# Projecting B and C of a Mamba2-style block as plain float32 matmuls instead of three-term split matmuls

## The chip, the cores and the metric

The kernel runs on the 8 cores of one Trainium2 chip, in one launch. No core talks to another: each computes one half sequence (128 tokens) of the output, and needs the 128 tokens before them too. The metric is the device time of the slowest core, in microseconds (us). TensorE (PE in the profile) does matmuls, and its weight loads are listed apart as PEld; VectorE is DVE, ScalarE is ACT, GpSimd is POOL, and SyncE (SP) only issues DMAs here.

## The reference, cut to what matters

Input x is (4, 256, 512). The layer norm of x goes to a state-space block and, in parallel, to a ternary feed-forward block; the result is x + mixer * silu(ffn).

```python
xn = layernorm(x)
zxbcdt = xn @ in_proj_w.T            # gate 8192 | x 8192 | B 1024 | C 1024 | dt 128
xBC = silu(conv4(x|B|C) + conv_b)    # causal, depthwise, 4 taps
dt = softplus(dt + dt_bias); A = -exp(A_log)
# chunked scan over 128 heads of 64 channels, 8 groups sharing one B and C (128 states each):
#   Y = ((C B^T) * decay) (x dt)  +  D x        , decay = exp of cumulated A dt
y = rmsnorm_by_group(Y * silu(gate)) * norm_w
mixer = y @ out_proj_w.T
ffn = (silu(xn @ gate_w.T) * (xn @ up_w.T)) @ down_w.T     # ternary weights times scales
out = x + mixer * silu(ffn)
```

## The kernel before

Each core holds the normalised x transposed, 512 channels as 4 blocks of 128 partitions by T = 256 tokens (128 earlier ones, 128 of its own). All float32 weights are multiplied in three terms of a faster format (float32r): weight and x are each split into a high part and a remainder, and PE adds hi*hi, hi*lo and lo*hi.

The weights come as 105 items of 128x1024 float32 (512 KB): one for dt, then for each of the 16 units of 512 channels two "x" items, two gate items ("g") and two output items ("o"), and for each of the 8 groups (two units) one "bc" item with the group's B and C. An item goes through five steps: SP issues its DMA into one of NRAW = 7 raw slots (`weights`, L255); ACT copies it to float32r, its high part (`high`, L394); POOL subtracts to get the remainder (`low`, L312; the first four items are done by DVE, L599); PE multiplies (`project`, `gate`, `put_out`). High and low parts have NSPLIT = 8 slots each. SP may refill a raw slot when the remainder of the item in it is done, seven items earlier, and does all this in one fixed order, so that a wait of SP holds back every DMA behind it. `wait_hi` and `wait_lo` (L207, L210) count the items split so far.

PE runs 16 steps. Step s projects the x channels of unit s, finishes the scan and the gate of unit s-1, puts out unit s-2, and does a piece of the feed-forward. An even step also starts with B and C of its group, into the bank `p_bc`: four matmuls' worth of 256 columns for B and 132 for C, times three terms, 24 matmuls. Two steps, one even and one odd, are called a pair here: 13 items, four x, four g, four o and one bc. Every engine's order is written out by hand. In an even step ACT does, in order, the output's high part, the first conv tap of B and C, the conv's silu, and the first items of the next step; in an odd step it starts with conv and output work, then makes the bc item's high part ahead of the first x item's, and at its end it computes the exponents of the decays for the next group from rows that SP loads (`decay_rows`, 1024 KB, L264). POOL also issues the feed-forward's weight loads (L329).

The projection's weight operand, in one line of each kind: L894 `for m, (w, a) in enumerate(((hi, xh), (hi, xl), (lo, xh)))`.

Of the kernel before, what the change touches and what calls it, by code (L numbers as in the profile page):

```python
# [82 lines left out]
            if (kind != "dt" and s == {"bc": 2 * u, "x": u, "g": u + 1, "o": u + 2}[kind])]  # L83


def lo_by_vector(n):

    return n < 4


def lo_count(n):

    return sum(lo_by_vector(m) == lo_by_vector(n) for m in range(n + 1))


def block_of(u, p):
# [10 lines left out]
def build(nc, x_in, w_items, prev_flag, conv_w, conv_b, dt_bias, a_log, d_in, norm_w,  # L107
          gate_t, up_t, down_t, gate_s, up_s, down_s, out):
    with ExitStack() as keep:
        def sb(name, shape, dt=F32):  # L110
            return keep.enter_context(nc.sbuf_tensor(name, shape, dt))
# [4 lines left out]
        def sem(name):  # L116
            return keep.enter_context(nc.semaphore(name))
# [14 lines left out]
        stats, mv = sb("stats", [P, 2, 6]), sb("mean_var", [P, 2, 2])  # L132
        var_eps, rstd = sb("var_eps", [P, 2]), sb("rstd", [P, 2])
        xh, xl = sb("xn_hi", [P, KH, T], F32R), sb("xn_lo", [P, KH, T], F32R)

        dt_t, ez = sb("dt_by_head", [P, T]), sb("ez", [P, T])
        dt, adt = sb("dt", [P, 2, NH]), sb("a_dt", [P, 2, NH])
# [39 lines left out]
        stat_done, var_ready, rstd_done, xn_done = (  # L177
            sem(n) for n in ("stat_done", "var_ready", "rstd_done", "xn_done"))
        tr_done, hi_done, lo_done = sem("xn_transposed"), sem("xn_hi_done"), sem("xn_lo_done")
        z_mm, z_done, soft, ea_done, dtt_done = (  # L180
            sem(n) for n in ("z_mm", "z_done", "softplus_steps", "exp_a_done", "dt_by_head_done"))
        dt_tr, dt_done, adt_done, sums_mm, rows_done, rows_stored, cum_done, esuf_done, ecum_done, dprev_done = (
# [22 lines left out]
        rest_done, total_done, stored = sem("rest_done"), sem("total_done"), sem("out_stored")  # L205

        def wait_hi(engine, n):  # L207
            engine.wait_ge(w_hi_done, n + 1)
# [43 lines left out]
        with nc.Block() as block:  # L252
            @block.sync
            def _(sp):
                def weights(n):  # L255

                    if n >= NRAW:
                        wait_lo(sp, n - NRAW)
                    sp.dma_start(raw[n % NRAW][:, 0:width(n)], w_items[n, :, 0:width(n)]).then_inc(w_in[n % NRAW], 16)  # L259

                def decay_rows(g):

                    after(sp, yo_mm, 2 * (g - 1))
                    sp.dma_start(flat(lm[g % 2]), cum_dram[g * HPG:(g + 1) * HPG, :].rearrange("h t -> (h t)")  # L264
                                 .partition_broadcast(P)).then_inc(cum_in[g % 2], 16)

                def ffn_scale(f):
                    after(sp, f_free, f - 1)
                    row = (gate_s, up_s)[f % 2][f // 2 * FC:(f // 2 + 1) * FC]
                    sp.dma_start(scale_row[f % 2][:, :], row.partition_broadcast(P)).then_inc(scale_in[f % 2], 16)  # L270

                sp.dma_start(x[:, 0, :], x_in[0:OWN, :]).then_inc(x_loaded[0], 16)
                sp.dma_start(x[:, 1, :], x_in[OWN:T, :]).then_inc(x_loaded[1], 16)
                weights(0)
                for n in step_items(0):
                    weights(n)
                ffn_scale(0)
                ffn_scale(1)

                ahead = step_items(1)  # L280
                for n in ahead[0:6]:
                    weights(n)
                sp.wait_ge(rows_stored, 16)
                decay_rows(0)
                for s in range(1, UNITS):
                    ahead = step_items(s + 1)
                    if s % 2 == 0:
                        for n in ahead[0:6]:
                            weights(n)
                        if 2 <= s - FFN_FROM + 1 < FPROJ:  # L290
                            ffn_scale(s - FFN_FROM + 1)
                    else:
                        for n in ahead[0:6]:
                            weights(n)
                        if 2 <= s - FFN_FROM + 1 < FPROJ:
                            ffn_scale(s - FFN_FROM + 1)
                        if (s + 1) // 2 < G:
                            decay_rows((s + 1) // 2)
                        for n in ahead[6:7]:
                            weights(n)  # L300

                ahead = step_items(UNITS + 1)
                for n in ahead[0:2]:
                    weights(n)

                sp.wait_ge(total_done, 1)
                sp.dma_start(out, oacc[:, :]).then_inc(stored, 16)
                sp.wait_ge(stored, 16)

            @block.gpsimd  # L310
            def _(pool):
                def low(n):  # L312
                    if lo_by_vector(n):
                        return
                    wait_hi(pool, n)
                    cs = slice(0, width(n))
                    pool.tensor_tensor(wlo[n % NSPLIT][:, cs], raw[n % NRAW][:, cs],  # L317
                                       whi[n % NSPLIT][:, cs].bitcast(F32), ALU.subtract).then_inc(lo_pool, 1)

                def ffn_load(w):  # L320

# [71 lines left out]
            def _(act):  # L393
                def high(n):  # L394

                    act.wait_ge(w_in[n % NRAW], 16 * (n // NRAW + 1))
                    if n >= NSPLIT:
                        kind, u, p = ITEMS[n - NSPLIT]
                        act.wait_ge(*{"dt": (z_mm, 1), "bc": (x_mm, BLOCKS * u + 1), "x": (x_mm, block_of(u, p) + 1),
                                      "g": (g_mm, 2 * u + p + 1), "o": (out_mm, 2 * u + p + 1)}[kind])  # L400
                    cs = slice(0, width(n))
                    act.activation(whi[n % NSPLIT][:, cs], raw[n % NRAW][:, cs], ACT.Copy).then_inc(w_hi_done, 1)  # L402

                def first_tap(m):

# [191 lines left out]
            @block.vector  # L597
            def _(dve):
                def low(n):  # L599
                    if not lo_by_vector(n):  # L600
                        return
                    wait_hi(dve, n)
                    cs = slice(0, width(n))
                    dve.tensor_tensor(wlo[n % NSPLIT][:, cs], raw[n % NRAW][:, cs],
                                      whi[n % NSPLIT][:, cs].bitcast(F32), ALU.subtract).then_inc(lo_dve, 1)

                def conv(m):

# [260 lines left out]
            def _(pe):  # L869
                def item(kind, u, p):  # L870

                    n = AT[kind, u, p]
                    wait_hi(pe, n)
                    wait_lo(pe, n)
                    return whi[n % NSPLIT], wlo[n % NSPLIT]

                def project(kind, u, p):

                    hi, lo = item(kind, u, p)
                    if kind == "bc":  # L880
                        bank = pbc
                        after(pe, f_free, 2 * u - FFN_FROM)
                        after(pe, gram_done, u)
                    else:
                        bank = px[p]
                        if u == 0:
                            pe.wait_ge(lo_done, 2)
                        else:
                            pe.wait_ge(taps, 6 * (block_of(u - 1, p) + 1))
                    for t in range(2):  # L890
                        n = CHALO if kind == "bc" and t else T
                        for k in range(KH):
                            ks = slice((t * KH + k) * P, (t * KH + k + 1) * P)
                            for m, (w, a) in enumerate(((hi, xh), (hi, xl), (lo, xh))):  # L894
                                last = pe.matmul(bank[:, t * T:t * T + n], w[:, ks], a[:, k, T - n:T],  # L895
                                                 start=k == 0 and m == 0, stop=k == KH - 1 and m == 2)
                        if t == 1:
                            last.then_inc(x_mm, 1)
# [137 lines left out]


                a = 0
                project("bc", a // 2, 0)
                dt_transposes()  # L1040
                decay_sums()
                project("x", a, 0)
                project("x", a, 1)
                for s in range(1, UNITS):
                    a, b, c = s, s - 1, s - 2
                    if s % 2 == 0:
                        project("bc", a // 2, 0)
                        project("x", a, 0)
                        y_transposes(c)
                        gate(b)  # L1050
                        project("x", a, 1)
# [4 lines left out]
                        ffn(s - FFN_FROM)  # L1056
                        from_own(b)
                    else:
                        project("x", a, 0)
                        project("x", a, 1)  # L1060
                        if c >= 0:
                            y_transposes(c)
                        gram(b // 2)
# [100 lines left out]
```

## Time and profile before

| | before |
|---|---|
| median of 3 runs | 362.23 us (360.78 to 362.67) |
| profiled execution | 361.93 us; slowest core's span 360.4 us |
| spans of the 8 cores | 349.5 to 360.4 us |
| PE, PEld busy | 313.0 us (87%), 274.6 us (76%) |
| ACT, POOL, DVE busy | 276.0 (77%), 266.3 (74%), 256.5 us (71%) |
| DMA | 77.97 MB, mean 216 GB/s |
| chain that ended last | DMA 25%, ACT 22%, PE 20%, issue 14%, POOL 8%, DVE 6% |

The 1.5 us between time and span lie around the first and last instruction. Busy times of PE are those of pipelined matmuls, so they overlap; what one matmul costs the stream is the distance of two starts. The main part, from 58 to 330 us, is seven pairs of steps; before it lies the loading of x and the first weights, behind it the last unit. The columns of each kind of view are told with the first group of rows that comes from it.

### The profile page before, as it was taken

What the parts mean: (1) busy time and instruction counts of PE and PEld (TensorE: products, weight loads), DVE (VectorE), ACT (ScalarE), POOL (GpSimd) and SP (SyncE); (2) the same over time, 40 slices, a digit from 0 to 9 for tenths busy, and PEclk for the clock granted to TensorE, in tenths of its full rate; (3) what the DMA queues carried; (4) which work ended last, traced back from release to release, by engine and by line L of the source; (5) the groups of instructions that cost most, each with busy time, mean ns of one, the idle gap of its engine ahead of it and who ended that gap; (6) DMA issues with size and microseconds to landing.
All of it is one profiled execution on the core that took longest, in us unless ns stands there. A gap on an engine that the chain in (4) does not pass through costs nothing.

```text
span 360.4 us, 7142 instructions; the slowest of 8 cores (349.5 to 360.4 us)
## 1 busy us (share of the span) xinstructions
PE 313.0 (87%) x1990; PEld 274.6 (76%) x1990; DVE 256.5 (71%) x517; ACT 276.0 (77%) x508; POOL 266.3 (74%) x133
## 2 busy tenths in 40 slices
PE   0538599899999999999989989998999899986764
PEld 0539598788897979898878879896989688874643
DVE  2442849396948887597939797778776995879663
ACT  0524899997869895998499898879888997975320
POOL 2003609996898969896998799986999499949500
PEclk9997699999999999999999999999999999999697
DMA  4986797699979998899999865986497748740000
GB/s 92 279 112 243 211 296 254 193 275 287 222 270 274 357 181 297 236 247 262 252 295 314 258 241 176 321 232 244 150 280 253 261 171 238 226 120 2 1 1 29
DMA packets 20918, 77.97 MB, mean 216 GB/s; under 512 B 2832, under 2 KB 4368, under 8 KB 19472
## 3 DMA queue, kind: packets, MB, share of 16 engines
q1 hardware_dynamic: 17856, 65.81, 61.0%
q0 software_dynamic: 1728, 11.01, 10.4%
q10 hardware_dynamic: 1296, 0.70, 1.4%
q8 instruction: 17, 0.28, 0.3%
q14 instruction: 21, 0.17, 0.2%
HBM read 77.18 MB, written 0.33 MB: 215 GB/s over the span
## 4 chain that ended last, share of the span: by engine, by line
DMA 25%; ACT 22%; PE 20%; issue 14%; POOL 8%; DVE 6%; SPq 3%; ACTq 1%; DVEq 0%; POOLq 0%
DMA w_raw<-in_w_items 24%; ACT w_hi L402 8%; POOL w_lo L317 8%; PE p_x L895 6%; PE p_o L926 4%; PE p_g L912 3%; ACT decay L444 3%; PE p_y_own L976 2%; SPq L259 2%; ACT y_hi L429 2%; DVE x_conv L615 2%; PE p_bc L895 2%; ACT decay L450 2%; ACT L421 1%; PE p_t L940 1%
## 5 line engine op out<-in xcount | busy, mean ns | idle before, releaser
L317 POOL TENSOR_TENSOR w_lo<-w_raw,w_hi 128x1024 fp32r<-128x1024 f32 x101 | 253.5, 2539 | 68.0 <-ACT w_hi L402 67.8
L402 ACT ACTIVATE w_hi<-w_raw 128x1024 fp32r<-128x1024 f32 (+1 forms) x105 | 107.0, 1053 | 26.9 <-DMA w_raw<-in_w_items 26.9
L615 DVE SCALAR_TENSOR_TENSOR x_conv<-p_x,conv_cols,x_conv 128x255 f32<-128x255 f32 (+2 forms) x192 | 77.6, 472 | 15.3 <-ACT x_conv L413 14.9
L895 PE MATMUL p_x<-xn_hi,w_hi 128*128 128x256 f32 x256 | 75.4, 294 | 4.0 <-DVE x_conv L615 4.0
L895 PE MATMUL p_x<-xn_lo,w_hi 128*128 128x256 f32 x256 | 74.1, 290 | 0.0
L895 PE MATMUL p_x<-xn_hi,w_lo 128*128 128x256 f32 x256 | 74.0, 289 | 0.0
L895 PEld LDWEIGHTS p_x<-xn_hi,w_hi 128*128 128x128 f32 x256 | 50.9, 199 | 4.4 <-issue 4.2
L895 PEld LDWEIGHTS p_x<-xn_lo,w_hi 128*128 128x128 f32 x256 | 50.9, 199 | 0.3
L895 PEld LDWEIGHTS p_x<-xn_hi,w_lo 128*128 128x128 f32 x256 | 50.7, 198 | 0.0
L679 DVE SCALAR_TENSOR_TENSOR y_lo<-p_t,norm_w_cols,y_hi 128x128 fp32r<-128x128 f32 x64 | 18.0, 344 | 32.6 <-ACT y_hi L429 32.6
L444 ACT ACTIVATE decay<-decay,cum 128x128 f32<-128x128 f32 x128 | 38.3, 391 | 1.7 <-DMA decay<-cum_rows_dram 1.7
L630 DVE TENSOR_TENSOR decay<-decay,gram_own 128x1024 f32<-128x1024 f32 x16 | 38.5, 2406 | 0.0
L976 PEld LDWEIGHTS p_y_own<-x_dt_own,decay 128*128 128x128 f32 x256 | 30.3, 192 | 10.0 <-issue 9.7
L429 ACT ACTIVATE y_hi<-p_t,norm_w_cols 128x128 fp32r<-128x128 f32 x64 | 18.1, 365 | 25.2 <-PE p_t L947 25.2
L413 ACT ACTIVATE x_conv<-p_x,conv_bias,conv_cols 128x256 f32<-128x256 f32 x64 | 32.4, 561 | 4.2 <-PE p_x L895 4.1
L976 PE MATMUL p_y_own<-x_dt_own,decay 128*128 128x64 f32 x256 | 31.0, 274 | 2.5 <-DVE x_dt_own L641 1.7
L926 PE MATMUL p_o<-w_hi,y_hi 128*128 128x512 f32 x64 | 27.0, 422 | 2.9 <-DVE y_lo L679 2.9
L912 PE MATMUL p_g<-w_hi,xn_hi 128*128 128x512 f32 x64 | 27.5, 430 | 1.5 <-POOL w_lo L317 1.5
L940 PE MATMUL p_t<-ident,x_conv 128*128 128x128 f32 x128 | 19.6, 276 | 8.2 <-DVE x_dt_prev L636 3.9
L912 PE MATMUL p_g<-w_lo,xn_hi 128*128 128x512 f32 x64 | 25.8, 403 | 0.0
L926 PE MATMUL p_o<-w_lo,y_hi 128*128 128x512 f32 x64 | 25.8, 403 | 0.0
L912 PE MATMUL p_g<-w_hi,xn_lo 128*128 128x512 f32 x64 | 25.7, 402 | 0.0
(125 smaller groups left out, 583.6 us busy)
## 6 DMA issues: line engine op xcount, KB each, us to landing
w_raw<-in_w_items SPq DMA_DIRECT2D x104, 512.0 KB, 7.1
decay<-cum_rows_dram SPq DMA_DIRECT2D x8, 1024.0 KB, 11.4
ffn_w<-in_gate_t POOLq DMA_DIRECT2D x4, 896.0 KB, 12.3
ffn_w<-in_up_t POOLq DMA_DIRECT2D x4, 896.0 KB, 9.1
ffn_w<-in_down_t POOLq DMA_DIRECT2D x3, 1024.0 KB, 10.0
ffn_scale<-in_gate_s SPq DMA_DIRECT2D x4, 224.0 KB, 11.1
ffn_scale<-in_up_s SPq DMA_DIRECT2D x4, 224.0 KB, 11.1
x_tok<-in_x SPq DMA_DIRECT2D x2, 256.0 KB, 4.4
```

The lines of the kernel that those rows point to most:

```text
L317: pool.tensor_tensor(wlo[n % NSPLIT][:, cs], raw[n % NRAW][:, cs], whi[n % NSPLIT][:, cs].bitcast(F32), ALU.subtract).then_inc(lo_pool, 1)
L402: act.activation(whi[n % NSPLIT][:, cs], raw[n % NRAW][:, cs], ACT.Copy).then_inc(w_hi_done, 1)
L413: act.activation(dst, src, ACT.Identity, scale=cw[:, col, TAPS - 1:TAPS], bias=cb[:, col:col + 1]).then_inc(tap0, 1)
L429: last = act.activation(yh[:, t, :], pt[:, t * P:(t + 1) * P], ACT.Copy, scale=nw[:, at:at + 1])
L444: last = act.activation(lm[g % 2][:, h, :], lm[g % 2][:, h, :], ACT.Relu, bias=cum[:, at:at + 1], scale=-1.0)
L615: dve.scalar_tensor_tensor(dst[:, s:], src[:, 0:n - s], cw[:, col, TAPS - 1 - s:TAPS - s], dst[:, s:], ALU.mult, ALU.add).then_inc(taps, 1)
L630: dve.tensor_tensor(part, part, gm[:, :].unsqueeze(1).broadcast_to([P, HPU, OWN]), ALU.mult).then_inc(m_done, 1)
L895: last = pe.matmul(bank[:, t * T:t * T + n], w[:, ks], a[:, k, T - n:T], start=k == 0 and m == 0, stop=k == KH - 1 and m == 2)
L912: last = pe.matmul(pg[:, :], a[:, k, own], w[:, ws], start=k == 0 and m == 0, stop=k == KH - 1 and m == 2)
L926: last = pe.matmul(po[:, :], a[:, t, :], w[:, ws], start=u % 2 == 0 and t == 0 and m == 0, stop=u % 2 == 1 and t == UT - 1 and m == 2)
L940: last = pe.transpose(pt[:, t * P:(t + 1) * P], xc[u % 2][:, t, tokens], ident[:, :])
L976: last = pe.matmul(pyo[:, hs], lm[u // 2 % 2][:, u % 2 * HPU + h, :], xso[:, hs], start=True, stop=True)
```

## The change

B and C are no longer split. PE multiplies the bc item straight from its raw slot, as float32, with a float32 copy of the normalised x (`xn_full`), one matmul in place of three. ACT and POOL skip the bc items; the places in the 8 slots of high and low parts are counted over the other 97 items. SP now may refill the raw slot of a bc item only when PE has multiplied it. DVE makes the float32 copy at the start, two 128x512 copies out of PSUM.

```diff
+def is_split(n):
+    return ITEMS[n][0] != "bc"
+SPLIT = [n for n in range(NITEMS) if is_split(n)]
+PLACE = {n: i for i, n in enumerate(SPLIT)}
...
             def _(sp):
                 def weights(n):
-                    if n >= NRAW:
+                    if n >= NRAW and is_split(n - NRAW):
                         wait_lo(sp, n - NRAW)
+                    elif n >= NRAW:
+                        sp.wait_ge(x_mm, BLOCKS * ITEMS[n - NRAW][1] + 1)
...
             def _(pool):
                 def low(n):
-                    if lo_by_vector(n):
+                    if lo_by_vector(n) or not is_split(n):
                         return
...
             def _(act):
                 def high(n):
+                    if not is_split(n):
+                        return
...
+                for c in range(2):
+                    cs = slice(c * P, (c + 1) * P)
+                    dve.tensor_copy(xf[:, :, cs], px[c][:, :].rearrange("p (k t) -> p k t", k=KH)).then_inc(full_done, 1)
...
+                def project_bc(g):
+                    at = AT["bc", g, 0]
+                    pe.wait_ge(w_in[at % NRAW], 16 * (at // NRAW + 1))
+                    if g == 0:
+                        pe.wait_ge(full_done, 2)
+                    after(pe, f_free, 2 * g - FFN_FROM)
+                    after(pe, gram_done, g)
                     for t in range(2):
+                        n = CHALO if t else T
+                        for k in range(KH):
+                            ks = slice((t * KH + k) * P, (t * KH + k + 1) * P)
+                            last = pe.matmul(pbc[:, t * T:t * T + n], raw[at % NRAW][:, ks], xf[:, k, T - n:T],
+                                             start=k == 0, stop=k == KH - 1)
+                    last.then_inc(x_mm, 1)
```

SP's DMAs at the end of the loads for an even step and the start of those for the odd step behind it, before (`w_raw6` gets the even step's last item, `w_raw0` the odd step's first; `w_lo_by_gpsimd` is POOL's count of remainders):

```order
L270 DMA ffn_scale1<-in_up_s 128x448 [waits ffn_bank_read]
L264 DMA decay0<-cum_rows_dram 128x2048 [waits y_own_mm]
L259 DMA w_raw6<-in_w_items 128x1024 [waits w_lo_by_gpsimd]
L259 DMA w_raw0<-in_w_items 128x1024 [waits w_lo_by_gpsimd]
L259 DMA w_raw1<-in_w_items 128x1024 [waits w_lo_by_gpsimd]
L259 DMA w_raw2<-in_w_items 128x1024 [waits w_lo_by_gpsimd]
```

And in the changed kernel (`x_mm` is PE's count of finished projections):

```order
L283 DMA ffn_scale1<-in_up_s 128x448 [waits ffn_bank_read]
L277 DMA decay0<-cum_rows_dram 128x2048 [waits y_own_mm]
L272 DMA w_raw6<-in_w_items 128x1024 [waits w_lo_by_gpsimd]
L272 DMA w_raw0<-in_w_items 128x1024 [waits x_mm]
L272 DMA w_raw1<-in_w_items 128x1024 [waits w_lo_by_gpsimd]
L272 DMA w_raw2<-in_w_items 128x1024 [waits w_lo_by_gpsimd]
```

The order of the DMAs is the same; the odd step's first item, into the slot that held B and C, now waits for PE, and the items behind it wait with it.

ACT in an odd step, before (`w_in0` and so on are the arrivals of raw slots; the first `w_hi` row is the bc item):

```order
L421 ACTIVATE x_conv<-x_conv 128x512 [waits taps]
L455 ACTIVATE square,sum_squares<-y 128x512 [waits y_done,squares_done]
L402 ACTIVATE w_hi<-w_raw 128x1024 [waits w_in0,out_mm]
L413 ACTIVATE x_conv<-p_x,conv_bias,conv_cols 128x256 [waits x_mm,x_transposed]
L413 ACTIVATE x_conv<-p_x,conv_bias,conv_cols 128x256
L402 ACTIVATE w_hi<-w_raw 128x1024 [waits w_in1,out_mm]
L402 ACTIVATE w_hi<-w_raw 128x1024 [waits w_in2,x_mm]
```

And in the changed kernel:

```order
L436 ACTIVATE x_conv<-x_conv 128x512 [waits taps]
L470 ACTIVATE square,sum_squares<-y 128x512 [waits y_done,squares_done]
L428 ACTIVATE x_conv<-p_x,conv_bias,conv_cols 128x256 [waits x_mm,x_transposed]
L428 ACTIVATE x_conv<-p_x,conv_bias,conv_cols 128x256
L417 ACTIVATE w_hi<-w_raw 128x1024 [waits w_in1,out_mm]
L417 ACTIVATE w_hi<-w_raw 128x1024 [waits w_in2,out_mm]
```

The copy of the bc item is gone, and what stood behind it moves up by one place; POOL's order loses the same item.

## Rows read from the trace of the kernel before

**Rows 1.** Timeline of POOL, core 4: start us, us, engine, line, what.
```profile
135.72 0.57 POOL L341 TENSOR_TENSOR y_rstd<-y_var_eps,minus_half 128x1 f32<-128x1 f32 x1
174.57 0.56 POOL L341 TENSOR_TENSOR y_rstd<-y_var_eps,minus_half 128x1 f32<-128x1 f32 x1
190.50 14.18 POOL L317 TENSOR_TENSOR w_lo<-w_raw,w_hi 128x1024 fp32r<-128x1024 f32 x6 [1.46 <-ACT w_hi L402]
```

**Rows 2.** Timeline of POOL, core 7.
```profile
126.46 0.57 POOL L341 TENSOR_TENSOR y_rstd<-y_var_eps,minus_half 128x1 f32<-128x1 f32 x1
164.58 0.56 POOL L341 TENSOR_TENSOR y_rstd<-y_var_eps,minus_half 128x1 f32<-128x1 f32 x1
```

**Rows 3.** Waits of PE, 58 to 330 us: who for whom, us, times, longest.
```profile
PE p_t L940 <- ACT x_conv L421: 3.6, 9, 0.8
PE p_t L940 <- DVE x_dt_prev L636: 2.9, 4, 1.0
PE p_g L912 <- POOL w_lo L317: 1.5, 2, 0.8
PE p_y_own L976 <- DVE x_dt_own L641: 0.9, 2, 0.4
```

**Rows 4.** Chain of waits, 160 to 200 us: start us, us, what.
```profile
165.64 14.16 DMA w_raw<-in_w_items
187.97 0.53 ACT x_conv L421
188.74 0.62 PE p_t L940 x4
192.63 0.86 PE p_y_prev L966 x2
```

**Rows 5.** Timeline of ACT, core 4.
```profile
169.53 2.94 ACT L402 ACTIVATE w_hi<-w_raw 128x1024 fp32r<-128x1024 f32 x3
179.94 1.06 ACT L402 ACTIVATE w_hi<-w_raw 128x1024 fp32r<-128x1024 f32 x1 [4.54 <-DMA w_raw<-in_w_items]
189.28 1.07 ACT L402 ACTIVATE w_hi<-w_raw 128x1024 fp32r<-128x1024 f32 x1
```

**Rows 6.** Timeline of PE, core 4.
```profile
163.77 0.39 PE L955 MATMUL p_bc<-bc_conv 128*128 128x128 f32 x2
163.99 0.39 PE L956 MATMUL p_bc<-bc_conv 128*128 128x128 f32 x2
175.64 0.36 PE L895 MATMUL p_bc<-xn_hi,w_hi 128*128 128x256 f32 x1
177.16 0.23 PE L895 MATMUL p_bc<-xn_hi,w_hi 128*128 128x132 f32 x1
178.45 0.33 PE L895 MATMUL p_x<-xn_hi,w_hi 128*128 128x256 f32 x1
```

**Rows 7.** Groups by line and shape: busy us, mean ns of one, idle before.
```profile
L966 PE MATMUL p_y_prev<-x_dt_prev,gram_prev 128*128 128x512 f32 x32 | 16.4, 593 | 0.0
L317 POOL TENSOR_TENSOR w_lo<-w_raw,w_hi 128x1024 fp32r<-128x1024 f32 x101 | 253.5, 2539 | 68.0 <-ACT w_hi L402 67.8
L402 ACT ACTIVATE w_hi<-w_raw 128x1024 fp32r<-128x1024 f32 x104 | 106.3, 1057 | 26.9 <-DMA w_raw<-in_w_items 26.9
L727 DVE COPY ffn_y<-p_bc 128x512 f32<-128x512 f32 x1 | 0.7, 682 | 0.0
```

**Rows 8.** Timelines of DVE and POOL, core 4.
```profile
18.12 1.22 DVE L604 TENSOR_TENSOR w_lo<-w_raw,w_hi 128x1024 fp32r<-128x1024 f32 x1 [1.85 <-ACT w_hi L402]
53.34 1.22 DVE L630 TENSOR_TENSOR decay<-decay,gram_own 128x1024 f32<-128x1024 f32 x1
168.88 5.74 POOL L317 TENSOR_TENSOR w_lo<-w_raw,w_hi 128x1024 fp32r<-128x1024 f32 x2 [3.30 <-ACT w_hi L402]
169.00 3.38 DVE L630 TENSOR_TENSOR decay<-decay,gram_own 128x1024 f32<-128x1024 f32 x1
```

**Rows 9.** DMAs of the weight items: time from issue to landing.
```profile
DMA to landing us min/median/max: 3.1/7.1/23.3
```

More of the change, by code:

```diff
@@ L91, in lo_count @@
 def lo_count(n):
-    return sum(lo_by_vector(m) == lo_by_vector(n) for m in range(n + 1))
+    return sum(lo_by_vector(m) == lo_by_vector(n) for m in SPLIT if m <= n)
 def block_of(u, p):
@@ L394, in high @@
                 def high(n):
+                    if not is_split(n):
+                        return
                     act.wait_ge(w_in[n % NRAW], 16 * (n // NRAW + 1))
-                    if n >= NSPLIT:
-                        kind, u, p = ITEMS[n - NSPLIT]
-                        act.wait_ge(*{"dt": (z_mm, 1), "bc": (x_mm, BLOCKS * u + 1), "x": (x_mm, block_of(u, p) + 1),
+                    if PLACE[n] >= NSPLIT:
+                        kind, u, p = ITEMS[SPLIT[PLACE[n] - NSPLIT]]
+                        act.wait_ge(*{"dt": (z_mm, 1), "x": (x_mm, block_of(u, p) + 1),
                                       "g": (g_mm, 2 * u + p + 1), "o": (out_mm, 2 * u + p + 1)}[kind])
                     cs = slice(0, width(n))
-                    act.activation(whi[n % NSPLIT][:, cs], raw[n % NRAW][:, cs], ACT.Copy).then_inc(w_hi_done, 1)
+                    act.activation(whi[PLACE[n] % NSPLIT][:, cs], raw[n % NRAW][:, cs], ACT.Copy).then_inc(w_hi_done, 1)
                 def first_tap(m):
@@ L599, in low @@
                 def low(n):
-                    if not lo_by_vector(n):
+                    if not lo_by_vector(n) or not is_split(n):
                         return
@@ L874, in item, with project @@
                     wait_lo(pe, n)
[L875 to L883, printed above, removed]
-                    else:
[L885 to L889, printed above, removed]
+                    return whi[PLACE[n] % NSPLIT], wlo[PLACE[n] % NSPLIT]
+                def project_bc(g):
[5 more added lines that the diff above has]
+                    after(pe, gram_done, g)
+                    for t in range(2):
+                        n = CHALO if t else T
[4 more added lines that the diff above has]
+                    last.then_inc(x_mm, 1)
+                def project(u, p):
+                    hi, lo = item("x", u, p)
+                    bank = px[p]
+                    if u == 0:
+                        pe.wait_ge(lo_done, 2)
+                        pe.wait_ge(full_done, 2)
+                    else:
+                        pe.wait_ge(taps, 6 * (block_of(u - 1, p) + 1))
                     for t in range(2):
-                        n = CHALO if kind == "bc" and t else T
                         for k in range(KH):
@@ L894, in project @@
                             for m, (w, a) in enumerate(((hi, xh), (hi, xl), (lo, xh))):
-                                last = pe.matmul(bank[:, t * T:t * T + n], w[:, ks], a[:, k, T - n:T],
+                                last = pe.matmul(bank[:, t * T:(t + 1) * T], w[:, ks], a[:, k, :],
                                                  start=k == 0 and m == 0, stop=k == KH - 1 and m == 2)
@@ L1038, in _ @@
                 a = 0
-                project("bc", a // 2, 0)
+                project_bc(a // 2)
                 dt_transposes()
                 decay_sums()
-                project("x", a, 0)
-                project("x", a, 1)
+                project(a, 0)
+                project(a, 1)
                 for s in range(1, UNITS):
```

22 lines of the change are left out of this document (12 added, 10 removed).

## The prediction

> **What bounds the kernel now.** I read the timelines first for a period, then PE's waits, then the chain. One pair of steps takes 38.85 us on the slowest core, the distance of POOL's two marks at 135.72 and 174.57 [rows 1]; on the fastest core it takes 38.12 us [rows 2]. So some 0.7 us of each pair of the slowest core come from what differs between cores, and the rest is common to all.
>
> Of PE's time from 58 to 330 us little is left to win: its four largest waits sum to 8.9 us, 3.6 of them on conv outputs by ACT, 2.9 and 0.9 on DVE, and only 1.5 on the remainders by POOL [rows 3]. PE is therefore close to being the bound by itself; ACT and POOL, which the change relieves most, wait more than they are waited for.
>
> The chain shows a second circle of nearly the same length. An even step's last item is issued at 165.64 and lands 14.16 us later; that releases ACT's copy at 179.94, after 4.54 us of waiting; ACT then works without a gap to the odd step's first copy at 189.28; POOL makes six remainders from 190.50 for 14.18 us, to 204.68, and that frees the slot for the same item of the next pair [rows 1, 4, 5]. From 165.64 to 204.68 is 39.0 us, the period. PE feels the circle at one place: the conv output at 187.97 releases PE at 188.74 [rows 4], one of the nine waits of the first line of [rows 3]. The bc item's copy and remainder are not on this circle: they are done in the odd step, at 168.88, while the item of the circle is still in flight [rows 8].
>
> **The change part by part.**
>
> PE, projections. 24 matmuls of B and C run from 175.64 to 178.45, 2.81 us: 1.52 us for the twelve of 256 columns, 1.29 us for the twelve of 132 [rows 6], that is 0.127 and 0.108 us each. A plain float32 matmul is recorded as two (32 records for the 16 of line 966 [rows 7]). The trace has none of 256 columns, so from both sides: a 512-column one takes 0.86 us [rows 4], a 128-column one 0.22 us [rows 6]. The four of 132 columns I take at the 128-column row, 0.22 us. The four of 256 columns lie between 0.22 and 0.86; 0.43, which is half the one and twice the other, is my value. Then 4 x 0.43 + 4 x 0.22 = 2.60 us, and with about 0.06 us of handing over 2.66: 0.15 us less per group. Seven of the eight groups lie on PE's path; the first has idle PE time behind it. Sum: -1.0 us. The ends: all eight at 0.22 give 1.76 us (-7 us over seven groups); the 256-column ones at 0.86 give 4.32 us (+11 us).
>
> Here a rule speaks against the change. The Trainium skill (FP8 and Floating Point Precision, TensorE Precision Notes) says that true FP32 takes four passes through the array. The rows agree in cost for wide matmuls, and four passes against three terms would be a loss. But at 132 columns a term costs almost what it does at 256, 0.108 against 0.127 us, so there three terms lose more than their columns. The rule as a rival stands below.
>
> ACT and POOL. Per pair one copy of 1.06 us and one remainder of 2.54 us go [rows 7], 8.5 and, for the seven that POOL did, 17.8 us over the run. Most of it turns into longer waits. Where it reaches PE:
> (a) The first gates. POOL's remainders are late there once, 1.5 us in two waits [rows 3]. POOL's first item of that batch goes, and the next starts one ACT operation later than the removed one did: about 2.54 - 1.06 = 1.5 us earlier. With a little left of the second wait I take -1.2 us.
> (b) The circle of the first half. ACT enters it one copy earlier, 1.06 us. Behind that, POOL reaches its feed-forward loads and the next remainders some 2 to 3 us earlier in the odd step, so DMAs start earlier and the queue that holds the item of the circle for 14.16 us is shorter. I do not see how much of it the DMA engines can use: between 0 and the 0.7 us per pair by which core 7 is faster, over three pairs 0 to 2.1 us. PE cannot gain more than its waits there. I take -1.2 us in all; ends -0.2 and -2.5.
>
> DVE. Line 630 takes 1.22 us when it runs alone, 3.38 us when it starts at 169.00, 0.12 us after POOL's remainder of the bc item at 168.88 [rows 8]. Without that item POOL starts only behind ACT's first x copy, which moves from 169.53 to 168.5 [rows 5] and ends at 169.5: DVE starts first, and gets back 2.1 us in each odd step. The Trainium skill (SBUF, Who interferes with whom) says the same: a VectorE instruction with two SBUF inputs and a GpSimd instruction that reads SBUF block each other whole, and the first to start goes first. By that rule line 630 stays near 1.2 to 1.6 us in odd steps. PE waits for what stands behind it, x_dt_own, only 0.9 us in two waits [rows 3], of which a part is plain handing over: -0.5 us.
>
> DVE, start. Two float32 copies at 0.68 us [rows 7] stand where one remainder of 1.22 us went; DVE waits 1.85 us before its next remainder [rows 8], which hides them. Uncovered they would cost 0.14 us. Cost 0.
>
> SP. The slot of the bc item was free when its remainder was done, the first of the two of 168.88 to 174.62, so near 171.5 [rows 8]; now it is free when PE has multiplied it, near 178.4 [rows 6]. Behind it wait the odd step's first three items in SP's order. ACT needs the first at 189.28, 10.9 us later [rows 5]. The item of the circle lands at 179.80 [rows 4], so the queue is full until then and the late ones lose nearly nothing; a median DMA lands in 7.1 us [rows 9]. Cost 0, with 3 to 4 us to spare.
>
> Sum: -1.0 - 1.2 - 1.2 - 0.5 = -3.9 us; I take 0.4 us off, since (a) and (b) share the same start: -3.5. Against the profiled 361.93 us this is 358.4; that execution lies 0.3 us under the median of its runs, so 358.7 us. Without PE's unknown ends the range is 356 to 361.
>
> **Rivals.**
>
> One, no change: the first half stays bound by the DMA queue, so (b) gives nothing and (a) is lost in the circle again. Left are -1.0 and -0.5: 360.7 us. For it: the slowest core's excess over core 7 is waiting for DMAs [rows 1, 2]. Against: ACT's earlier entry.
>
> Two, slower: SP's new wait. If the odd step's first item lands more than 10.9 us after PE's release, ACT stands still in front of it, and every conv tap and gate behind it in its order is late. With the 14.16 us of the item of the circle it would be 3.3 us per pair; three pairs of the full queue give +9.9, less the 3.5: 368.6 us. For it: three loads now leave SP at once, next to POOL's feed-forward loads. Against: they join a queue that is draining.
>
> Three, slower: passes. If time went by passes, four for three, a group would cost 3.75 us, +0.94, over seven groups +6.6 in place of -1.0: 366.3 us. That is where the rule on passes leads; the 128-column row of 0.22 us is against it at 132 columns.
>
> Four, more: DVE's 2.1 us and ACT's 1.06 us per pair also clear the conv and x_dt waits. The 8.9 us of [rows 3] and PE's 1.0 would all go: 352.3 us.
>
> **How the numbers follow.** Forecast 358.7 us, chance 0.52; rival one 0.27, two 0.10, three 0.05, four 0.06. A measurement of this kernel tells about 0.5% from no change, 1.8 us: faster is below 360.4, slower above 364.0. The forecast lies below 360.4 in nine of ten, rival one in one of four: 0.47 + 0.07 + 0.06 = 0.60 faster, 0.15 slower, 0.25 same. The range takes in the forecast, rival one and part of four and two: 354.5 to 363.0.
>
> **What would show it.** In the profile after: the B and C projection lasts 2.6 to 2.7 us with 16 records; line 630 is short in odd steps; POOL no longer holds PE at the first gates; SP's waits name PE's x_mm once per pair, with no new wait of ACT for its first item in even steps; ACT's 4.54 us wait shrinks. A pair near 38.1 us on the slowest core would be the forecast, 38.6 rival one. Wrong it would be with 256-column matmuls away from 0.43 us, or with ACT waiting at the first item.

## The result: 369.2 us, slower than before

The changed kernel takes 369.23 us (median of four runs, 367.84 to 371.26), the kernel before 361.5 us on the same chip: a ratio of 1.022, interval 1.0176 to 1.0263. The forecast was 358.7 us and its range ended at 363.0. Some executions of any of these kernels are a few per cent longer, at a lower granted clock on some cores; the medians and ratios here leave such executions out. The profiled execution took 370.04 us, with 368.5 us of span on core 1.

| | before | after |
|---|---|---|
| spans of the 8 cores | 349.5 to 360.4 us | 342.2 to 368.5 us |
| PE, ACT, POOL, DVE busy (slowest core) | 313.0, 276.0, 266.3, 256.5 us | 318.1, 269.3, 245.6, 249.5 us |
| DMA | 77.97 MB, 216 GB/s | 77.96 MB, 212 GB/s |

The cores have parted. These are the spans and granted clocks of the changed kernel:

```profile
core 0: 351.3 us, clock 0.965
core 1: 368.5 us, clock 0.940
core 2: 360.0 us, clock 0.962
core 3: 342.2 us, clock 0.978
core 4: 343.0 us, clock 0.978
core 5: 364.3 us, clock 0.952
core 6: 367.4 us, clock 0.953
core 7: 347.0 us, clock 0.973
```

Cores 3, 4 and 7 are faster than any was before, cores 1, 5 and 6 slower than all were. They have parted two by two: in each of the four executions, and for each of the neighbours 0 and 1, 2 and 3, 4 and 5, 6 and 7, one core is 11.0 to 25.7 us ahead of the other (1.9 to 9.6 us in the kernel before). In three of the four pairs of neighbours it is not always the same one. Through what neighbours act on each other is not shown by any run here. The metric is the slowest. Where its time goes is read from POOL's marks, as in [rows 1]; first core 1 after, then core 4 before.

```profile
94.40 0.56 POOL L354 TENSOR_TENSOR y_rstd<-y_var_eps,minus_half 128x1 f32<-128x1 f32 x1
134.48 1.56 POOL L354 TENSOR_TENSOR y_rstd<-y_var_eps,minus_half 128x1 f32<-128x1 f32 x1
177.84 1.55 POOL L354 TENSOR_TENSOR y_rstd<-y_var_eps,minus_half 128x1 f32<-128x1 f32 x1
221.84 0.56 POOL L354 TENSOR_TENSOR y_rstd<-y_var_eps,minus_half 128x1 f32<-128x1 f32 x1
...
297.38 0.56 POOL L354 TENSOR_TENSOR y_rstd<-y_var_eps,minus_half 128x1 f32<-128x1 f32 x1
```

```profile
96.88 0.56 POOL L341 TENSOR_TENSOR y_rstd<-y_var_eps,minus_half 128x1 f32<-128x1 f32 x1
...
213.70 0.56 POOL L341 TENSOR_TENSOR y_rstd<-y_var_eps,minus_half 128x1 f32<-128x1 f32 x1
...
290.30 0.56 POOL L341 TENSOR_TENSOR y_rstd<-y_var_eps,minus_half 128x1 f32<-128x1 f32 x1
```

Three pairs of the first half now take 40.1, 43.4 and 44.0 us, 127.4 in all against 116.8: +10.6 us. The two pairs behind them take 75.5 against 76.6: -1.1. The first mark comes 2.5 us sooner, and from the last mark shown to the end it is 71.1 against 70.1 us. The sum, +8.1 us, is the difference of the spans. So the loss lies in the three pairs in which two of the feed-forward's weight loads start per pair (behind them it is one); the start and the two pairs behind gained, and the end lost 1.0 us.

**What SP does there.** SP's waits on core 1 over the whole run, and ACT's and PE's in the main part (60 to 330 and 94 to 262 us): who for whom, us, times, longest.

```profile
SPq L222 <- POOL w_lo L330: 121.3, 61, 4.5
SPq L271 <- PE p_bc L907: 116.1, 7, 18.6
```

```profile
ACT w_hi L417 <- DMA w_raw<-in_w_items: 19.9, 12, 3.7
```

```profile
PE p_t L969 <- DVE y_lo L694: 10.8, 3, 3.9
```

SP stands for PE once per pair, 116.1 / 7 = 16.6 us each time, and while it stands it issues nothing. In all SP does not stand much longer than before; what is new is that it does so in one piece. From 94 to 230 us it stands 70.3 us for PE on core 1, at the longest 18.6, and 52.3 for POOL; on core 4 before:

```profile
SPq L211 <- POOL w_lo L317: 112.5, 45, 5.4
```

The windows of core 1 show the queue running dry (us, busy times of PE, PEld, DVE, ACT and POOL, granted clock, DMA share, GB/s):

```profile
168.50:174.50 6.00, 2.15 (x11) 1.56 (x10) 4.14 (x14) 5.97 (x14) 0.00 (x0) 0.94 1.03 417
174.50:180.50 6.00, 6.00 (x26) 5.22 (x25) 5.22 (x6) 5.67 (x7) 5.01 (x3) 0.78 0.51 150
180.50:186.10 5.60, 5.60 (x37) 4.84 (x36) 5.60 (x10) 5.31 (x16) 5.60 (x3) 1.00 0.00 0
186.10:192.00 5.90, 5.90 (x41) 5.45 (x41) 2.74 (x8) 3.24 (x11) 5.88 (x4) 1.00 0.81 239
192.00:198.00 6.00, 6.00 (x42) 5.49 (x41) 4.25 (x13) 4.72 (x8) 4.25 (x4) 1.00 1.03 281
198.00:204.00 6.00, 5.92 (x39) 4.92 (x38) 5.65 (x13) 1.76 (x4) 6.00 (x3) 1.00 1.01 392
```

From 180.5 to 186.1 not a byte moves; then the DMA engines fill up, and ACT is busy 3.2 of 5.9 and later 1.8 of 6.0 us. PE had stood in the first of these windows (2.15 of 6 us), and its granted clock falls to 0.78 in the next and is 1.00 again behind it. PE does nothing from 170.5 to 172.5 us and works 0.48 us in the next two; then come two at half of the clock, the lower of its two levels (1.2 of 2.4 GHz):

```profile
174.50:176.50 2.00, 2.00 (x8) 1.83 (x7) 1.22 (x2) 2.00 (x3) 1.01 (x1) 0.50 1.22 363
```

The chain of waits on the same core joins the pieces:

```profile
146.23 15.84 DMA w_raw<-in_w_items
...
183.50 2.70 PE p_bc L907 x16
186.26 0.33 SPq L272
186.68 0.38 SPq L272
187.15 0.38 SPq L272
187.63 0.38 SPq L272
188.10 15.73 DMA w_raw<-in_w_items
```

The timelines of SP, POOL and ACT put the instructions to it:

```profile
186.26 2.30 SPq L272 DMA_DIRECT2D w_raw<-in_w_items  x5
```

```profile
187.35 0.59 POOL L342 DMA_DIRECT2D ffn_w<-in_up_t  x1
```

```profile
200.47 1.07 ACT L417 ACTIVATE w_hi<-w_raw 128x1024 fp32r<-128x1024 f32 x1 [1.80 <-DMA w_raw<-in_w_items]
203.97 1.06 ACT L417 ACTIVATE w_hi<-w_raw 128x1024 fp32r<-128x1024 f32 x1 [2.43 <-DMA w_raw<-in_w_items]
```

PE's B and C release the slot; SP issues in 2.3 us the five loads that had piled up behind it, and POOL's feed-forward load (896 KB) starts in the middle. The first three of the five land 3.9, 5.7 and 7.3 us after their issue, in good time; the fourth and fifth, issued behind POOL's load, take 12.7 and 15.7 us, and ACT stands 1.80 and 2.43 us for them, the second time until 203.9. Then ACT's taps and the outputs behind them are late, PE waits (3.9 us at the longest), and with PE the next B and C, that is SP's next release. That closes a circle of 41.9 us, from the load of 146.23 to that of 188.10, where the old one had 39.0.

On core 4 of the same execution SP stands as well (100.3 us in 7 waits) and its queue runs dry as well, but the first five pairs take 37.1 to 37.8 us, and ACT stands only 4.7 us for loads, 1.4 at the longest. Its windows, POOL's next feed-forward load, and the fourth load of its burst, with the us from issue to landing at the end:

```profile
163.50:167.00 3.50, 3.50 (x25) 3.29 (x25) 3.22 (x5) 3.13 (x9) 3.50 (x2) 1.00 0.00 0
167.20:173.00 5.80, 5.80 (x40) 5.31 (x40) 1.84 (x8) 5.80 (x19) 5.78 (x4) 1.00 0.96 299
```

```profile
168.92 0.59 POOL L342 DMA_DIRECT2D ffn_w<-in_up_t  x1
```

```profile
w_raw<-in_w_items SPq DMA_DIRECT2D x1, 512.0 KB, 8.7
```

Here four loads had piled up, not five; POOL's load starts behind all four, and they land after 4.0 to 8.7 us. A fifth, issued beside POOL's, takes 10.0 us. Core 1 has a like case at the start of its fourth pair, where one feed-forward load per pair is left: its queue is dry for longer than in the windows above, and the pair takes 38.4 us.

```profile
221.80:229.20 7.40, 7.40 (x50) 6.49 (x49) 6.39 (x9) 7.40 (x19) 7.40 (x5) 1.00 0.00 0
```

So an empty queue by itself costs little; it costs where the burst behind it and the feed-forward's loads come at once. That core 1's engines, full from 192 to 198 us, move 281 GB/s where they moved 417 before, may come from what the neighbour loads; no run here separates that.

### The profile page after: what moved, and what is told of

Its sections match the earlier page's. It is cut to its first block, busy times and chain, and to the rows that moved or that the text cites. A ratio compares the mean times of both kernels' runs of the same rounds, so it can differ in the third digit from the quotient of the medians.

```text
span 368.5 us, 6971 instructions; the slowest of 8 cores (342.2 to 368.5 us)
## 1 busy us (share of the span) xinstructions
PE 318.1 (86%) x1926; PEld 279.6 (76%) x1926; DVE 249.5 (68%) x518; ACT 269.3 (73%) x500; POOL 245.6 (67%) x126
## 2 busy tenths in 40 slices
DMA packets 20917, 77.96 MB, mean 212 GB/s; under 512 B 2832, under 2 KB 4368, under 8 KB 19472
## 4 chain that ended last, share of the span: by engine, by line
DMA 26%; ACT 23%; PE 22%; issue 13%; DVE 7%; SPq 4%; POOL 3%; ACTq 1%; DVEq 0%; POOLq 0%
DMA w_raw<-in_w_items 24%; ACT w_hi L417 7%; PE p_o L955 5%; PE p_x L924 3%; ACT x_conv L428 3%; POOL w_lo L330 3%; PE p_bc L907 3%; PE p_g L941 3%; DVE x_conv L630 3%; SPq L272 3%; PE p_y_own L1005 2%; ACT decay L459 2%; ACT L465 2%; PE p_t L969 2%; DMA decay<-cum_rows_dram 2%
## 5 line engine op out<-in xcount | busy, mean ns | idle before, releaser
L330 POOL TENSOR_TENSOR w_lo<-w_raw,w_hi 128x1024 fp32r<-128x1024 f32 x94 | 230.7, 2478 | 96.7 <-ACT w_hi L417 96.1
L417 ACT ACTIVATE w_hi<-w_raw 128x1024 fp32r<-128x1024 f32 (+1 forms) x97 | 98.9, 1051 | 30.8 <-DMA w_raw<-in_w_items 30.8
L1005 PEld LDWEIGHTS p_y_own<-x_dt_own,decay 128*128 128x128 f32 x256 | 31.6, 196 | 6.7 <-issue 6.3
L969 PE MATMUL p_t<-ident,x_conv 128*128 128x128 f32 x128 | 21.8, 298 | 15.9 <-DVE y_lo L694 10.8
L969 PEld LDWEIGHTS p_t<-ident,x_conv 128*128 128x128 f32 x128 | 16.3, 153 | 21.5 <-issue 19.9
L645 DVE TENSOR_TENSOR decay<-decay,gram_own 128x1024 f32<-128x1024 f32 x16 | 31.0, 1939 | 0.0
L955 PE MATMUL p_o<-w_hi,y_hi 128*128 128x512 f32 x64 | 27.9, 437 | 2.9 <-DVE y_lo L694 2.9
L955 PE MATMUL p_o<-w_hi,y_lo 128*128 128x512 f32 x64 | 26.1, 408 | 0.0
```

The lines of the kernel that those rows point to most:

```text
L330: pool.tensor_tensor(wlo[PLACE[n] % NSPLIT][:, cs], raw[n % NRAW][:, cs], whi[PLACE[n] % NSPLIT][:, cs].bitcast(F32), ALU.subtract).then_i ...
L417: act.activation(whi[PLACE[n] % NSPLIT][:, cs], raw[n % NRAW][:, cs], ACT.Copy).then_inc(w_hi_done, 1)
L645: dve.tensor_tensor(part, part, gm[:, :].unsqueeze(1).broadcast_to([P, HPU, OWN]), ALU.mult).then_inc(m_done, 1)
L955: last = pe.matmul(po[:, :], a[:, t, :], w[:, ws], start=u % 2 == 0 and t == 0 and m == 0, stop=u % 2 == 1 and t == UT - 1 and m == 2)
L969: last = pe.transpose(pt[:, t * P:(t + 1) * P], xc[u % 2][:, t, tokens], ident[:, :])
L1005: last = pe.matmul(pyo[:, hs], lm[u // 2 % 2][:, u % 2 * HPU + h, :], xso[:, hs], start=True, stop=True)
```

## The experiments

Ratios are to runs of the kernel before on the same chip, whose medians are 360.4 to 360.6 us. The theory is the circle above: SP's hold.

**A slot of its own for B and C.** Seven slots go on in a ring for the 97 split items; bc has an eighth buffer, which is refilled after PE's previous B and C, a whole pair ahead, so that SP never stands for it.

```diff
+        raw_bc = sb("w_raw_bc", [P, IW])
...
-                    elif n >= NRAW:
-                        sp.wait_ge(x_mm, BLOCKS * ITEMS[n - NRAW][1] + 1)
+                    if not is_split(n):
+                        g = ITEMS[n][1]
+                        if g > 0:
+                            sp.wait_ge(x_mm, BLOCKS * (g - 1) + 1)
+                        sp.dma_start(raw_bc[:, :], w_items[n, :, :]).then_inc(bc_in, 16)
+                        return
```

> The changed kernel, with a raw slot of its own for the bc item, beside the 7 that the other items share; SP no longer holds the other loads until PE has multiplied B and C. Theory A (SP's hold empties the DMA queue): the loss goes and the forecast gains remain, pairs of 37 to 38 us on all cores, 350 to 357 us. Theory B (the plain float32 matmuls themselves, by a lower granted clock): still 365 us or more. Theory C (POOL runs ahead and its feed-forward loads collide with the weights, with or without the hold): still 365 us or more.

Measured 354.67 us (353.69 to 355.56), ratio 0.9855 (0.9818 to 0.9893). SP's wait for PE is gone, and so is ACT's for loads:

```profile
SPq L224 <- POOL w_lo L337: 222.6, 83, 15.7
```

```profile
ACT w_hi L424 <- DMA w_raw<-in_w_items: 0.2, 1, 0.2
```

The first five pairs of its slowest core take 37.2 to 37.4 us, the sixth 39.1 (38.3 before). SP's longest wait from 94 to 230 us is 8.4 us, and it is for POOL. It beats both kernels; 14.6 us lie between it and the changed one, 13.2 by the ratios.

**The hold alone.** The kernel before, where the slot of bc waits for PE's B and C in place of POOL's remainder.

```diff
-                    if n >= NRAW:
+                    if n >= NRAW and ITEMS[n - NRAW][0] != "bc":
                         wait_lo(sp, n - NRAW)
+                    elif n >= NRAW:
+                        sp.wait_ge(x_mm, BLOCKS * ITEMS[n - NRAW][1] + 1)
```

> The kernel before, with one thing of the change alone: SP refills the slot of a bc item only when PE has multiplied it. B and C are still split in three terms. Theory A: slower than before by at least as much as the change, since the hold comes without the gains: 368 to 378 us, SP waiting for PE once per pair, pairs of 41 to 44 us on the worst cores. Theories B and C: as before, 361 to 363 us.

Measured 365.84 us, ratio 1.0161 (1.0118 to 1.0204): slower, by less than was expected. SP stands for PE 106.4 us in 7 waits. The pairs on the slowest core take 42.3, 39.7, 40.1 and then 38.3 us: the hold costs in the first half only.

**More slots, and none more.** Eight slots in the one ring, for the changed kernel and for the kernel before (first diff); then the kernel with a slot of its own with 6 shared slots, 7 in all as in the changed kernel (second diff).

```diff
-NRAW = 7
+NRAW = 8
```

> The changed kernel with 8 raw slots in place of 7, still in one ring: the hold now stands one load later, ahead of the odd step's second item, and one more load is in flight. Theory A: a part of the loss goes, 352 to 364 us. Theories B and C: 366 us or more.

> The kernel before with 8 raw slots in place of 7: what the extra slot alone is worth. Theory A: little, 356 to 362 us, as the slowest core's excess comes from loads that land late. Theory B says nothing on it. If it reaches the time of the run with a slot of its own, that run's gain is the slot's and not the change's.

```diff
-NRAW = 7
+NRAW = 6
```

> The changed kernel with a slot of its own for bc and only 6 slots for all other weights, so 7 in all as in the changed kernel. Theory A (what costs is that SP stands for PE, not the number of slots): 354 to 362 us, and SP has next to no wait for PE. Theory K (the gain of the slot of its own was only the eighth buffer): 365 to 372 us.

Measured 358.45 us (0.9948, 0.9914 to 0.9982) for the changed kernel with eight; 361.9 us (1.004, 1.0003 to 1.0077) for the kernel before with eight; 357.5 us (0.9887, 0.9803 to 0.9971) for six and one. The eighth slot gives the kernel before nothing, and seven in all are enough for a gain when the one tied to PE is kept out of the ring. With eight in the ring SP still stands for PE, 106.4 us, and ACT for loads, 16.3 us, and less is gained than with a slot of its own.

**The hold at another place in the ring.** Same 7 slots, same wait in SP's code, same work; bc's load comes three items later in SP's order (`late` is true in even steps but the first), so that the load that waits for its slot is the odd step's fourth.

```diff
-        if s < UNITS and s % 2 == 0:
-            items.append(("bc", s // 2, 0))
...
-            items += [("g", s - 1, 0), ("g", s - 1, 1)]
+            items.append(("g", s - 1, 0))
+        if late:
+            items.append(("bc", s // 2, 0))
+        if 0 <= s - 1 < UNITS:
+            items.append(("g", s - 1, 1))
```

> The changed kernel with bc's load moved in the order of SP's loads: it is now the fourth item behind the even step's first instead of the one that frees its slot for the odd step's first load. The same 7 slots, the same wait of SP for PE, the same work on PE, ScalarE and GpSimd in the same order; only the load that stands behind the held slot is a later one, so that SP has issued more of the odd step's loads before it stands. Theory A (the loss is the empty queue: SP stands at an early load of the odd step, and the loads behind it come in one burst): the hold is shorter or harmless, 354 to 360 us. Theory H (any slot that PE and not GpSimd gives back costs as much, wherever it stands in the ring): 365 to 370 us. If bc itself now lands too late for PE, the time is above 370 us and PE waits for the load of bc.

Measured 356.1 us, ratio 0.9868 (0.979 to 0.9946). SP's wait for PE does not occur any more, though the instruction is there: by the time SP comes to the held slot, PE has given it back.

```profile
SPq L232 <- POOL w_lo L340: 225.1, 83, 14.3
```

So it is not the kind of release that costs, but where in the order of loads SP meets it. Pairs of 40.4 and 42.3 us are left on two of the eight cores, on the slowest behind a load for which ACT stands 7.1 us; that load is late without any hold, and why is open.

**Without the feed-forward's loads.** Both kernels, with these loads left out behind the first two, so that the feed-forward's branch is computed from wrong weights.

```diff
                 def ffn_load(w):
                     if w >= 2:
                         pool.wait_ge(f_mm, ffn_weight_item(w - 2) + 1)
+                        return
...
-                        pe.wait_ge(wf_in[w % 2], 16 * (w // 2 + 1))
+                        pe.wait_ge(wf_in[w % 2], 16)
```

> The changed kernel with its hold of the bc slot, without the feed-forward's weight loads behind the first two: the two buffers keep what they got first (parts of the down projection), so the feed-forward branch is computed from wrong weights; everything else is done. Theory D (the hold costs only because the DMA queue of the first half has no slack to make up a standstill): the loss goes and the gains stay, 338 to 350 us, and less than the kernel before without these loads. Rival E (the standstill of SP is too long by itself, whatever else is loaded): 356 us or more, and more than the kernel before without these loads.

> The kernel before with the same loads left out, so the feed-forward branch is computed from wrong weights. It is what the run above is compared with. Pairs of the first half fall from 38.9 to near 38.1 us on the slowest core and the start gets shorter by little: 346 to 356 us under either theory.

Measured 356.7 us (0.9865, 0.9787 to 0.9943) and 359.5 us (0.9981, 0.995 to 1.0013). Both came out above what was expected, the first where rival E's times lie, and the kernel before gains next to nothing. But the changed kernel is now the faster one, which E excludes, although SP still stands 104.7 us for PE; on the slowest core ACT's waits for loads are 2.0 us in place of 19.9, and the first five pairs take 37.2 to 37.5 us, as with a slot of its own. The dry queue does its harm where the burst behind it meets other loads.

**The split kept.** First the changed kernel, then the one with a slot of its own, in which ACT, POOL and DVE still split bc and PE doesn't use the parts. The slot of bc is then refilled when both POOL's remainder and PE's matmuls are done, and the parts take their places among the 8 slots of high and low parts again.

```diff
-                    if not is_split(n):
-                        return
```

> The changed kernel's plain float32 matmuls and its hold of the bc slot, but ACT and POOL still split the bc items as before (the parts are not used). Theory F (the POOL and ACT time that is freed makes the hold worse, since POOL's feed-forward loads come earlier and meet the burst of held loads): near the run with the hold alone, 363 to 367 us. Rival G (what ACT and POOL gain only helps, and the plain matmuls add to the loss): 369 us or more.

> The run with a raw slot of its own for the bc item, but ACT and POOL still split the bc items (the parts are not used). What is left of the change is PE's part, -1.0 us by the prediction, so 358 to 361 us if the gain of that run came from ACT, POOL and DVE; 354 to 356 us if it came from the plain matmuls or from the slot.

Measured 366.5 us (1.0187, 1.0105 to 1.0269; only three executions) and 361.74 us (1.0041, 1.0008 to 1.0075). The first can't be told from the changed kernel or from the hold alone, so it does not decide between theory F and rival G: under the hold the relief of ACT and POOL is worth nothing that shows. The second is 0.7 us above its expectation; beside the 1.004 of the kernel before with eight slots it says that PE's plain matmuls gain nothing that shows while bc is still split (the intervals would hide the 1.0 us of the forecast), and that the gain of the slot of its own comes with not splitting. What goes with it, the traces of DVE show. First the kernel with a slot of its own, then the one that still splits: DVE's product of decay and Gram matrix in odd steps (line 630 of the kernel before).

```profile
168.53 1.22 DVE L652 TENSOR_TENSOR decay<-decay,gram_own 128x1024 f32<-128x1024 f32 x1
```

```profile
170.61 3.38 DVE L653 TENSOR_TENSOR decay<-decay,gram_own 128x1024 f32<-128x1024 f32 x1
```

POOL's remainder of bc starts at 170.49 in the second, 0.12 us ahead of DVE, as in [rows 8].

**Each half of the split by itself.** The kernel with a slot of its own; ACT still copies bc, or POOL still subtracts it (without waiting for a copy), into a scratch that nothing reads.

```diff
+                        act.activation(bc_rest[:, :], raw_bc[:, :], ACT.Copy).then_inc(bc_rest_done, 1)
...
+                        pool.tensor_tensor(bc_rest[:, :], raw_bc[:, :], raw_bc[:, :], ALU.subtract).then_inc(bc_rest_done, 1)
```

> The kernel with a slot of its own for bc, in which ScalarE still copies each bc item (into a bfloat16 scratch that nothing reads), at the place in its order where it made the copy before; GpSimd still makes no remainder of it. It tells which relief the gain of the slot of its own comes from. Theory P (GpSimd's remainder, with the DVE instruction that it blocks: 2.5 and 2.1 us per pair): the gain stays, 354 to 357 us. Theory Q (ScalarE's copy, 1.06 us per pair, 7 pairs): the gain goes, 359 to 363 us, with pairs of about 38.3 us in the second half in place of 37.2.

> The kernel with a slot of its own for bc, in which GpSimd still makes one subtraction of the size of a remainder on each bc item (into a bfloat16 scratch that nothing reads), at the place in its order where it made the remainder before, but without waiting for a copy by ScalarE, which makes none. Theory P: the gain goes, 358 to 362 us, or a part of it, where GpSimd's subtraction now runs earlier than DVE's instruction and does not block it. Theory Q: the gain stays, 354 to 357 us, with pairs of 37.2 to 37.4 us.

Measured 353.66 us (0.9799, 0.9753 to 0.9845) and 352.0 us (0.9769, 0.9729 to 0.9809), both a little below the ranges for a gain that stays. Neither half takes the gain away. That is what GpSimd's theory said of the first, and its reservation of the second; ScalarE's theory is refuted by the first. In the second POOL's subtraction runs in what was waiting time, and is over before DVE's product starts:

```profile
123.44 1.88 POOL L338 TENSOR_TENSOR w_bc_rest<-w_raw_bc 128x1024 bf16<-128x1024 f32 x1
```

```profile
126.90 1.22 DVE L659 TENSOR_TENSOR decay<-decay,gram_own 128x1024 f32<-128x1024 f32 x1
```

So the profiles go by DVE's product: where it takes 3.1 to 3.4 us in odd steps, the fourth and fifth pair take 38.3 us (kernel before; split kept on a slot of its own); where it takes 1.22 us, 37.1 to 37.3 us (slot of its own; with ACT's copy; with POOL's subtraction). In the sixth pair the product takes 3.35 to 3.37 us in all five, and that pair takes 38.3 to 39.1. This goes together, but it is not shown that the product is the cause: not tried is the copy and the subtraction together without the block, so that the two could add up to something, and neither scratch takes a place among the 8 slots of high and low parts, as bc's parts do where the split is kept. Why the last kernel, the fastest of all, is a little faster than the one that does less is open too.

## Why the prediction was wrong, step by step

**SP, cost 0: the step that failed.** That the slot comes free only with PE's B and C was right, and so was its statement that the first of the three loads behind the slot is in time: it lands 3.9 us after its issue. Only that first load was weighed against ACT. What was left out is that SP keeps the queue full by being ahead, and that 16.6 us of standing in one piece use up that lead: the queue is empty when SP goes on, five loads come at once where three were counted, and on the slow cores the fourth and fifth, with the feed-forward's load ahead of them, are the late ones. The remark that the queue is full until the item of the circle lands was true, and the 5.6 us behind that landing are what it overlooked. Priced at 0, this step measured 14.6 us between the changed kernel and the one with a slot of its own (11.8 with seven slots in all), and 5.4 us where nothing else was changed. The runs without the feed-forward's loads, and with bc's load at another place, show that both the burst and what it meets are needed; why only one core of each two neighbours is hit stays open.

**Rival two was the one that came.** It gave SP's new wait 368.6 us, at a chance of 0.10; its place (three pairs of the full queue) and its side were right, its late item (the first) was not, so that 368.6 lies so near to 369.2 is luck. "They join a queue that is draining" was used against it; the windows show that the loads behind the drained queue are the late ones.

**PE, -1.0 us: duration right, worth nothing that shows.** The group of B and C takes 2.60 us from start to start on core 4 (163.25 to 165.85), against 2.81 in [rows 6] and 2.60 to 2.66 forecast:

```profile
163.25 2.85 PE L907 MATMUL p_bc<-xn_full,w_raw 128*128 128x256 f32 x16
165.85 0.36 PE L924 MATMUL p_x<-xn_hi,w_hi 128*128 128x256 f32 x1
```

The 16 records for 8 matmuls came as forecast, and the rival of the passes (3.75 us per group) did not. But the term rested on PE as nearly the bound by itself, and that is not borne out: with bc still split, eight slots with PE's plain matmuls gave the same ratio, 1.004, as eight without them, though 1.0 us is too little to be told apart there.

**ACT and POOL, -2.4 us.** POOL's wait at the first gates went, as (a) said. For term (b), the circle of the old queue: with the hold another circle took its place. Without the hold it may have paid: on the slowest core before, the first three pairs together are 1.9 us longer than three like the fourth and fifth, with a slot of its own 0.3 us. Which relief that comes from is not shown, as ACT's copy alone, or POOL's subtraction alone, came back without a loss.

**DVE, -0.5 us: mechanism right, size wrong.** The product is 1.22 us in odd steps on core 4 and in the kernel with a slot of its own, 3.38 before [rows 8]. The Trainium skill (SBUF — State Buffer, Who interferes with whom) has the two engines block each other by order of issue. The rows agree: 3.38 us with POOL's remainder first, 1.22 us with DVE first. The size was taken from the 0.9 us that PE is seen to wait for x_dt_own [rows 3]. A short product goes with 1.0 us less in the fourth and in the fifth pair, and 7.1 us lie between the kernels with a slot of its own with and without the split: if DVE's product is the cause, the wait that a stall shows at one place was taken for what the stall is worth. On core 1 of the changed kernel it is 3.08 us in two of the slow odd steps.

The sum of the terms, -3.5, is near the -5.8 us that the kernel with a slot of its own gained, but it is made up otherwise. Rival four's 352.3 us is nearer to the kernels without the hold (354.7, 353.7, 352.0), and it had named DVE's 2.1 us.

**Other steps.** The two start copies cost nothing that shows; the first mark of core 1 lies 2.5 us ahead of that of core 4 before. ACT's waits for loads, 14.9 us in all on core 4 before and 4.54 at the longest, shrank to 4.7 and 1.4 us on core 4 but grew to 19.9 us in 12 waits on core 1, which sets the time. Among the signs that would make it wrong, "ACT waiting at the first item" named the right engine and the wrong item.

## What to carry to other kernels

An engine that issues loads in one fixed order lives by its lead: before a slot's release is moved to a later consumer, ask how long the issuer will stand in one piece, what is queued behind it by then, and what else is loaded when it goes on; the last load of the burst is the one to price. The remedy is to keep the late slot out of the ring, or to number its item so that the issuer meets it late: both turned a loss of 2.2% into a gain of 1.3 to 1.5%. And the wait that one engine shows behind a stalled instruction is no bound on what the stall is worth: PE's wait here was 0.9 us in the whole run, and the kernels with and without the stall differ by 1.0 us in a pair.

## What the runs showed of the hardware

The first 512 KB load into an empty queue landed in 3.9 us; the fifth of five issued within 2.3 us, with an 896 KB load among them, took 15.7 us. Full DMA engines of one core moved 417 GB/s in one window and 281 in another (168.50 and 192.00, share 1.03 in both). PE's granted clock was 0.50, the lower of its two levels (1.2 of 2.4 GHz), from 174.5 to 176.5 us, after PE had been busy 0.48 us of the 4 before, and core 1 had 0.940 on the mean where core 4 had 0.978; how much of the slow cores' loss this makes was not measured apart.

The same work took 2.60 us in plain float32 matmuls of two records each, and 2.81 us in three float32r terms. The Trainium skill (FP8 and Floating Point Precision, TensorE Precision Notes) counts four passes through the array for true FP32. As a price of four against three terms that would be 3.75 us, which the trace doesn't show. The rows say why: a plain matmul goes nearly by its columns (0.22 us at 128, 0.86 at 512), while a float32r term costs 0.127 us at 256 columns and still 0.108 at 132 [rows 6], so that the three terms pay for more than their columns.
